# A graph layer on one core: VectorE's two long comparisons of a unit issued in four and six pieces

### What is the reference?

```python
h = jnp.maximum(_layernorm(x, axis=-1), 0.0)          # 12500 x 32
x_j, x_i = h[src], h[dst]                             # 412500 edges
msg = jnp.concatenate([x_i, x_j - x_i], axis=-1)
m = jax.nn.relu(msg @ W1 + b1)                        # 64
m = jax.nn.relu(m @ W2 + b2)                          # 128
m = jax.nn.relu(m @ W3 + b3)                          # 64
m = m @ W4 + b4                                       # 32
s = jax.ops.segment_sum(m, dst, num_segments=12500)
return x + s / jnp.maximum(cnt, 1.0)[:, None]
```

### What does the change do?

One comparison that fills an `OT` buffer (1024 columns) becomes four of 256 columns, and one that fills an `S_oh` buffer (18 blocks of 128) becomes six of three blocks. The operands, their types and the waits ahead of the first piece are as they were, nothing stands between the pieces, and the last piece signals what the one comparison signalled.

```diff
-nc.vector.tensor_tensor(OT[:, w % 2, :], rel_r[0:KA, w % RR, :], w_col[:].to_broadcast([KA, S]), ALU.is_equal).then_inc(ot_ready, 1)
+for c in range(0, S, S // 4):
+    last = nc.vector.tensor_tensor(OT[:, w % 2, c:c + S // 4], rel_r[0:KA, w % RR, c:c + S // 4],
+                                   w_col[:].to_broadcast([KA, S // 4]), ALU.is_equal)
+last.then_inc(ot_ready, 1)
...
-nc.vector.tensor_tensor(S_oh[:, w % 2, :, :], low_r[:, w % RR, :].unsqueeze(1).to_broadcast([P, LB, LC]),
-                        blk_col[:].unsqueeze(2).to_broadcast([P, LB, LC]), ALU.is_equal).then_inc(oh_ready, 1)
+for c in range(0, LB, LB // 6):
+    last = nc.vector.tensor_tensor(S_oh[:, w % 2, c:c + LB // 6, :],
+                                   low_r[:, w % RR, :].unsqueeze(1).to_broadcast([P, LB // 6, LC]),
+                                   blk_col[:, c:c + LB // 6].unsqueeze(2).to_broadcast([P, LB // 6, LC]), ALU.is_equal)
+last.then_inc(oh_ready, 1)
```

### What does the profiler show before the change?

One profiled execution on the slowest core, in us unless ns is written; L12 is line 12 of the kernel. 1 busy time (PEld: TensorE's weight loads), 2 busy tenths in 40 slices (PEclk: granted clock), 3 DMA queues, 4 the chain that ended last, 5 costly groups with the idle time before them and its releaser, 6 DMA issues. The chain is left out here.

```text
span 4533.2 us, 102790 instructions
## 1 busy us (share of the span) xinstructions
PE 3909.6 (86%) x34025; PEld 3097.9 (68%) x34025; DVE 2228.3 (49%) x3146; ACT 1549.6 (34%) x4098; POOL 3604.1 (80%) x2908
## 2 busy tenths in 40 slices
PE   2899888888888898988988988989898889888897
PEld 2677667666666676766766776767676667667676
DVE  5735664665566444444444444444444444444443
ACT  2342333333333333333333333333333333333334
POOL 6878888888888878787888788888788887888875
PEclk9977888788888888888888788888888888888887
DMA  5221111111111111111111111111111111111111
GB/s 158 51 45 36 36 41 39 37 40 38 39 37 38 39 39 38 38 38 38 38 38 39 38 39 38 38 38 39 38 38 38 38 38 38 39 38 38 38 39 33
DMA packets 329503, 188.40 MB, mean 42 GB/s; under 512 B 174158, under 2 KB 280183, under 8 KB 329067
## 3 DMA queue, kind: packets, MB, share of 16 engines
q0 software_dynamic: 91104, 93.41, 11.0%
q1 hardware_dynamic: 237329, 92.08, 8.8%
q10 hardware_dynamic: 884, 0.50, 0.0%
HBM read 172.29 MB, written 11.77 MB: 41 GB/s over the span
## 5 line engine op out<-in xcount | busy, mean ns | idle before, releaser
L168 POOL DMA_INDIRECT B_g<-B_tab,idx x2845 | 3579.5, 1258 | 871.2 <-issue 836.7
L981 DVE TENSOR_TENSOR big<-bank,big 33x42 f32 x806 | 155.2, 193 | 2218.6 <-PE bank L763 1912.8
L811 PE MATMUL bank<-ident,B_g 128*64 128x128 f32 x6448 | 628.2, 326 | 489.5 <-DMA B_g<-B_tab,idx 487.9
L770 PE MATMUL bank<-w,h 128*128 128x64 f32 x6448 | 1015.1, 307 | 0.0
L770 PEld LDWEIGHTS bank<-w,h 128*128 128x128 f32 x6448 | 897.2, 215 | 112.8 <-issue 35.0
L1004 DVE TENSOR_TENSOR S_oh<-low_r,blk_col 128x2304 bf16<-128x2304 int16 x379 | 966.7, 2551 | 0.0
L837 ACT ACTIVATE h<-bank 128x256 f32<-128x256 f32 x806 | 309.8, 384 | 1632.8 <-PE bank L770 1627.9
L822 PE MATMUL bank<-B_l,S_oh 128*128 128x192 bf16 x6822 | 826.5, 291 | 8.1 <-ACT rel_T L883 4.1
L811 PEld LDWEIGHTS bank<-ident,B_g 128*64 128x64 f32 x6448 | 445.2, 162 | 563.8 <-DMA B_g<-B_tab,idx 514.1
L822 PEld LDWEIGHTS bank<-B_l,S_oh 128*128 128x128 bf16 x6822 | 705.3, 116 | 122.4 <-issue 101.2
L847 ACT ACTIVATE h<-bank,b2c 128x512 f32<-128x512 f32 x806 | 554.0, 687 | 438.3 <-PE bank L795 438.3
(11 more groups left out here) (131 smaller groups left out, 1293.2 us busy)
## 6 DMA issues: line engine op xcount, KB each, us to landing
rel_r<-rel_tab SPq DMA_DIRECT2D x806, 64.0 KB
B_g<-B_tab,idx POOLq DMA_INDIRECT x2845
low_r<-low_tab SPq DMA_DIRECT2D x379, 32.0 KB
A_w<-A_tab SPq DMA_DIRECT2D x403, 15.8 KB
A_tab<-A_p SPq DMA_DIRECT2D x2, 1008.0 KB
big<-zeros SPq DMA_DIRECT2D x5, 322.3 KB
out_dram<-o_sb SPq DMA_DIRECT2D x10, 156.2 KB
big<-in_src SPq DMA_DIRECT2D x4, 384.0 KB
```

Of the source, the lines that this page charges most:

```text
L168: nc.gpsimd.indirect_dma_start(out=B_g[:, u, j, :], out_offset=None, in_=B_tab[:, :], in_offset=bass.IndirectOffsetOnAxis(ap=idx[:, u, j:j ...
L770: last = nc.tensor.matmul(z3[b][:, j * H3:(j + 1) * H3], h2[:, b, j * P:(j + 1) * P], w3[:], start=False, stop=(j == T - 1))
L811: last = nc.tensor.matmul(z1[b][f * H1:(f + 1) * H1, j * P:(j + 1) * P], B_g[:, u, f * 2 + j, :], ident[:], start=False, stop=(j == 1), ti ...
```

### How fast was the old version?

| | before |
|---|---|
| time, median of 3 runs (lowest to highest) | 4549.04 us (4538.8 to 4550.08) |
| the profiled execution: time, and span of its profile | 4535.2 us, 4533.2 us |
| TensorE busy (matmuls) | 3909.6 us, 86% |
| VectorE busy | 2228.3 us, 49% |
| ScalarE busy | 1549.6 us, 34% |
| GpSimd busy | 3604.1 us, 80% |
| TensorE's granted clock, mean | 0.841 of full speed |

### What was expected?

GpSimd's gathers were taken to bound the kernel. Longer blocks would add 379 x 0.30 + 403 x 0.18 = 187 us of holding to the 4549 us before, forecast as 4735 us, between 4665 and 4785.

### Did it help?

Faster: a run takes 7.6% less time than it did.

The changed kernel takes 4204.9 us (4199.64 to 4208.05) beside 4549.56 us before in the same comparison: a ratio of 0.9245, interval 0.9228 to 0.9263. It is 345 us faster; a time of 4735 us, 186 us slower, had been forecast.

A forecast was written before the change was run, and what follows sets the result against it.

The forecast's parts named there:

- GpSimd bounds the kernel: Main loop: GpSimd's 2845 gathers (3579.5 us) and the 871.2 us between them make 4451 of 4533 us.
- A gather is held to the end of the operation that runs when it asks: Gathers under VectorE's comparisons: mean 1258 ns against about 0.94 us undisturbed; one was held for 1.7 us.
- Pieces with no wait between them will follow each other in the same way, and one block will be held as before, only longer: Cut comparisons: no piece's end lets a gather in, inferred from a gather held through OT and the next VectorE operation.
- The lengths of the two blocks: VectorE: four OT pieces make 1.39 us instead of 1.21, six S_oh pieces 2.85 instead of 2.55.
- a gather is nearly always waiting when a block ends: End of each comparison: GpSimd pays almost all the added length, and VectorE's idle time absorbs nothing.
- the sum of 187 us: Added holding of gathers by both longer blocks: 379 x 0.30 + 403 x 0.18 = 187 us.
- S_oh's term: Six S_oh pieces: 0.30 us of added holding at each of 379 comparisons.
- OT's term: Four OT pieces: 0.18 us of added holding at each of 403 comparisons.
- The other side, 4070 us by TensorE's own work: If pieces' ends let gathers in, most of 905 us holding goes, until TensorE bounds at about 4070; faster had 0.11.

### Why was the prediction wrong?

The main cause of the outcome: GpSimd issues gathers nearly all the time, and of its 2845 gathers 904 were held up before the change, 740 of them to the end of one of VectorE's two long comparisons. With the S_oh comparison cut in six, a waiting gather gets in at the end of nearly every piece (562 of 582), and the holding under S_oh falls from 635 to 199 us. Put in alone, that half of the change brought the kernel to 4116.14 us, a ratio of 0.9039; the other half, OT in four, put in alone made it a little slower, 4568.67 us, a ratio of 1.0033 (1.0019 to 1.0048). Together they gave 0.9245.

- **GpSimd bounds the kernel: right.** In every run the gathers' total moved with the span. With the full change it fell by 332.1 us and the span by 332.0; with S_oh cut alone by 417.8 and 408.7 (4533.2 less 4124.5); with waits between OT's pieces by 621.4 and 616.0; with OT cut alone it rose by 36.4 and the span by 38.2.
- **A gather is held to the end of the operation that runs when it asks: right** for whole comparisons. By the Trainium skill, page "SBUF — State Buffer", section "Who interferes with whom", a VectorE instruction with two inputs in SBUF contends with a GpSimd instruction that reads SBUF. The trace agrees: both comparisons have two such inputs, and gathers end 0.82 us after one of them.
- **"Pieces with no wait between them will follow each other in the same way, and one block will be held as before, only longer": here it failed.** The step went from one pair of operations, the OT comparison and the sorting operation behind it, to all operations that start before the one ahead has ended. S_oh's pieces overlap by 0.08 us too and let gathers in. The trace of the kernel before held the counterexample: there a sorting operation starts 0.08 us before S_oh ends in 30 places, and in all 30 a waiting gather got in at the end of S_oh; behind OT it did so in 3 places of 40. One of the 30:

```profile
419.26 2.55 DVE L1004 TENSOR_TENSOR S_oh<-low_r,blk_col 128x2304 bf16<-128x2304 int16 x1
419.66 2.96 POOL L168 DMA_INDIRECT B_g<-B_tab,idx  x1 [0.30 <-issue]
...
421.73 1.21 DVE L902 TENSOR_TENSOR c_a<-p_h,bits 101x1024 int32<-101x1024 int32 x1
```

  The gather was let in at 419.66 + 2.96 - 0.82 = 421.80, and S_oh ends at 421.81. For OT's own pieces the step was mostly right: 174 of 253 gathers were held to the end or beyond. In the sorting stretch of the kernel after, the pattern on which the step rested is still there:

```profile
147.42 3.53 POOL L168 DMA_INDIRECT B_g<-B_tab,idx  x1 [0.31 <-issue]
147.57 1.42 DVE L1000 TENSOR_TENSOR OT<-rel_r,w_col 126x256 bf16<-126x256 uint8 x4
148.91 1.21 DVE L902 TENSOR_TENSOR c_a<-p_h,bits 101x1024 int32<-101x1024 int32 x1
```

  The gather was let in at 147.42 + 3.53 - 0.82 = 150.13; the sorting operation ends at 150.12. It was held through four pieces and the operation behind them.
- **The lengths of the two blocks: right**, a little short: 2.89 and 1.42 us measured, 2.85 and 1.39 forecast. That a gather is nearly always waiting when a block ends was right too for the kernel before, where one got in at the end of all 379 S_oh and of 361 of 403 OT comparisons. But a longer block costs this only if nothing gets in on the way. In the sum of 187 us (its terms add up to 186) S_oh's term of 379 x 0.30 = 114 us had the wrong sign: with S_oh cut alone the gathers became 417.8 us shorter. OT's term was 403 x 0.18 = 73 us. With OT cut alone the gathers became 36.4 us longer, but not under OT, where holding fell from 197 to 186 us; it rose under S_oh, from 635 to 680.
- **The other side, 4070 us by TensorE's own work: the mechanism came, the size did not.** The full change stopped at 4204.9 us because OT gave back part of the gain. And TensorE's work was no floor at 4070: with waits between OT's pieces the kernel took 3911.61 us. There TensorE waited for gathers 181.9 us instead of 487.9, its mean granted clock was 0.924 instead of 0.841, and its busy time fell from 3909.6 to 3534.7 us. The 4070 us stood without a working; it lies above the busy time of a kernel in which TensorE kept stopping, and that busy time shrank as the stops did.

Why most of OT's pieces keep a gather out and S_oh's do not is in part open. It is not the 256 columns of a piece (S_oh in nine pieces of 256 columns let in 676 of 697), nor the constant operand's form or type (264 and 273 us of holding under OT, as against 267). The overlap of the pieces has a part in it, for with a wait between them all 70 got in; but overlap alone is not enough, since S_oh's pieces overlap too. What goes with it in every kernel with OT in four overlapping pieces is the pace of the single OT. Where its first piece took 0.414 us or more, gathers got in at the end of the piece in which they asked, 76 of 76 with the full change and 99 of 102 with OT cut alone; where it took less, 3 of 177 and 4 of 188. As the pace is there before the gather asks, it is no effect of the gather. What sets the pace, and whether it is the cause or a sign of it, is open; the 8-bit type of OT's other input was not tried.

### What carries over to other kernels?

Where GpSimd's gathers set the pace, read a gather's shortest time against its mean, and find which VectorE operation ends a fixed time before each long gather ends; cutting that operation can be worth far more than its added overhead. Whether pieces without a wait let the other engine in must be measured for each operation: one pair of neighbours doesn't speak for others, so count all pairs in the trace before a forecast rests on one. A short wait between pieces, which cost 0.4 us of VectorE's idle time for each OT, let every held gather in here. Cut one operation at a time, as one of two cuts can hide a loss.

### What did the runs show of the hardware?

VectorE operations that start 0.07 to 0.08 us before the one ahead ends differ in whether a waiting gather gets in between: of the held gathers 562 of 582 did in the pieces of one comparison, 79 of 253 in those of another. In that other one it went by a pace that all four pieces mostly share: 76 of 76 where the first took 0.414 us or more, 3 of 177 where it took less. Once passed over at one end, the gather was mostly passed over at the following ones too; the one of 147.42 us took 3.53 us in this way. Where the pieces had a wait between them, the gather got in each time (70 of 70).

TensorE's granted clock was higher the shorter the gathers were: 0.841 in the mean at 1258 ns for a gather, 0.892 at 1141 ns, 0.911 at 1111 ns, 0.924 at 1040 ns. With 621 us less in the gathers TensorE's busy time was 375 us shorter as well (3909.6 less 3534.7), for the same 34,025 matmuls. By the two clocks alone 3909.6 us would become 3558, an estimate (3909.6 x 0.841 / 0.924), so the clock goes with nearly all of it.
